# The expert stage of a four-layer kernel: next rows turned ahead of the down products, one load of the expert number, loops written out

## Chip, core and metric

The kernel runs on one core of one Trainium2 chip. The metric is the device time of one launch in microseconds (us), the median of the runs of one kernel. An execution with the hardware profiler on gives a span (first to last instruction of the program) and its own device time beside it.

## What is computed

Four layers over x of 4 x 512 rows of 256 numbers, float32; each adds the layer norm of its result to its input. The second layer is a mixture of experts, and the change lies in it:

```python
def moe(x):                                   # x: 2048 x 256, normed
    logits = x @ router_w.T                   # 8 experts
    topk_vals, topk_ids = top_k(logits, 1)
    xs = x * sigmoid(topk_vals)
    for e in range(8):                        # only the rows whose id is e count
        routed += where(topk_ids == e, (silu(xs @ wg_e) * (xs @ wu_e)) @ w_down_e, 0)
    shared = (silu(x @ sg) * (x @ su)) @ shared_down
    return routed + shared                    # then x = x + layernorm(...)
x = x + layernorm(delta_attention(layernorm(x)))
x = x + layernorm(moe(layernorm(x)))
x = x + layernorm(linear_attention(layernorm(x)))
x = x + layernorm(layernorm(x) @ (weight * scale).T + bias)
```

Gate and up weights of an expert are one matrix of 256 x 1024, down weights 512 x 256.

## The kernel before

Each engine has its own hand-written list of instructions in `sandwich`; counting semaphores order them, and an engine works through its own list strictly in order. The first layer takes some 880 us of the span. Then x1 is made, normed, and routed: DVE finds each row's expert and its place, scales the rows (L881) and POOL scatters them (L541) by 16 indirect DMAs into `xs_d` in DRAM, sorted by expert and padded to whole tiles of 128 rows.

The expert stage then works on tiles of 128 rows. There are `NT` = 16 tiles for the shared expert and `JOBS` = 23 for the routed ones. `EARLY` = 6 shared tiles (n = 0 to 5) come first, while rows are scattered; then 23 routed tiles (n = 6 to 28); then the other 10 shared ones (n = 29 to 38, called late tiles here, t = 6 to 15), while POOL gathers the routed results (L556) and DVE adds them up and norms them (`x2_work`, L924).

A tile n goes through these steps. Its 256-wide rows lie in `xrow` (two buffers): of a shared tile DVE writes them (`norm_row`, L807), of a routed one a DMA in SyncE's queue brings them (`load_rows`, L430). TensorE transposes them with two transposes (`turn_row`, L1584, instructions at L1589), ScalarE copies them to `xj` (`row_turned`, L1212, at L1217). TensorE forms gate and up products, eight matmuls of 512 columns (`gate_up`, L1597, at L1605). ScalarE takes silu (L1226), DVE multiplies (`hidden`, L820, at L823). TensorE transposes the hidden rows with four transposes (`turn_hidden`, L1611, at L1617), ScalarE copies them (L1230), and TensorE forms the down products, eight matmuls of 256 columns (`down`, L1620, at L1626). ScalarE copies the result out, to `shared` (L1234) or to `yj` (L1256), and POOL stores a routed one to DRAM (`store_y`, L544).

These are interleaved over tiles. Per step TensorE does: hidden transposes of n-1, gate and up products of n, down products of n-1, row transposes of n+1. ScalarE does: copy of the hidden columns of n-1, silu of n, copy of the down result of n-1, copy of the rows of n+1. In the late tiles a pair of finished x2 tiles is transposed as well (`turn_x2`, L1696, at L1703) and copied by ScalarE (L1283) from t = 11 on; DVE there does, per tile: `norm_row` of t+1, `hidden` of t, and then a piece of `x2_work`, which waits for gathers and for POOL's powers (L514), which stand behind the 16 gathers in POOL's queue.

The expert of a routed tile is a number in SBUF. `expert(j)` (L1662) loads it into a register of TensorE's queue; each of `gate_up` and `down` calls it for itself, so there are two loads for each tile. Most of the routed tiles run in hardware loops of two tiles (`Fori`) on TensorE, ScalarE, DVE, SyncE and POOL; the last three are written out, and so are the late tiles. The first routed step, whose order matters below, reads:

```python
            turn_hidden(EARLY - 2, 0)
            gate_up(EARLY - 1, 1, E)
            down(EARLY - 2, 0, E)
            turn_sorted(0, 0, 16)
```

The functions follow as they stand in the profiled kernel.

Of the kernel before, what the change touches and what calls it, by code (L numbers as in the profile page):

```python
# [5 lines left out]
P = 128  # L6
# [3 lines left out]
NJ = S // P  # L10
# [80 lines left out]
def sandwich(nc, dram, out):  # L91
    with ExitStack() as ctx:
# [285 lines left out]
        def _(sp):  # L378
# [51 lines left out]
            def load_rows(j, par):  # L430

                sp.wait_ge(x_turned, j + EARLY - 1)
                sp.dma_start(xrow[:, par], xs_d[ds(j * P, P), :]).then_inc(xs_loaded[par], 16)

            with sp.Fori(0, JOBS // 2) as pair:
                load_rows(pair * 2, 0)
                load_rows(pair * 2 + 1, 1)
            load_rows(JOBS - 1, 0)
# [20 lines left out]
        def _(pool):  # L459
# [84 lines left out]
            def store_y(j, par):  # L544
                pool.wait_ge(y_out, j + EARLY + 1)
                pool.dma_start(ys_d[ds(j * P, P), :], yj[:, par]).then_inc(y_stored[par], 16)

            with pool.Fori(0, JOBS // 2) as pair:
                store_y(pair * 2, 0)
                store_y(pair * 2 + 1, 1)  # L550
            store_y(JOBS - 1, 0)
# [14 lines left out]
        def _(dve):  # L566
# [240 lines left out]
            def norm_row(u, t, par):  # L807

                if not (isinstance(u, int) and u < 2):

                    dve.wait_ge(x_turned, u - 1)
                dve.tensor_scalar(xrow[:, par], x1[:, ds(t, 1)].rearrange("p a d -> p (a d)"),
                                  lnm[:, ds(t + 4 * NJ, 1), 0], lnr[:, ds(t + 4 * NJ, 1)],
                                  ALU.subtract, ALU.mult).then_inc(xrow_ready, 1)
# [80 lines left out]
            with dve.Fori(0, JOBS // 2) as pair:  # L895
                for par in range(2):
                    hidden(pair * 2 + (EARLY + par), par)
# [135 lines left out]
        def _(act):  # L1033
# [178 lines left out]
            def row_turned(u, par):  # L1212
                act.wait_ge(x_turned, u + 1)
                if not (isinstance(u, int) and u < 2):
# [17 lines left out]
            def give_shared(n, t):  # L1232
                act.wait_ge(down_done, n + 1)
                act.copy(shared[:, ds(t, 1)].rearrange("p a d -> p (a d)"), mflat[1][:, 0:D]).then_inc(y_out, 1)  # L1234
# [3 lines left out]
            with act.Fori(0, (EARLY - 2) // 2) as pair:  # L1238
                for par in range(2):
                    n = pair * 2 + (par + 1)  # L1240
                    turned_hidden(n - 1, par)
                    silu(n, 1 - par)
                    give_shared(n - 1, n - 1)
                    row_turned(n + 1, par)
            for n in (EARLY - 1, EARLY):
                turned_hidden(n - 1, (n - 1) % 2)
                silu(n, n % 2)
                give_shared(n - 1, n - 1)
                row_turned(n + 1, (n + 1) % 2)

            def give_routed(j, par, stored):
                act.wait_ge(down_done, j + (EARLY + 1))
                if stored is not None:
# [4 lines left out]
            def routed_tile(pair, par):  # L1258
                n = pair * 2 + (EARLY + par + 1)
                turned_hidden(n - 1, par)  # L1260
                silu(n, 1 - par)
                give_routed(pair * 2 + par, par, None if isinstance(pair, int) else pair * 16)
                row_turned(n + 1, par)

            for par in range(2):
                routed_tile(0, par)
            with act.Fori(1, (JOBS - 1) // 2 - 1) as pair:
                for par in range(2):
                    routed_tile(pair, par)
            for j in range(JOBS - 2, JOBS + 1):  # L1270
                n = EARLY + j
                turned_hidden(n - 1, (n - 1) % 2)
                silu(n, n % 2)
                give_routed(j - 1, (j - 1) % 2, 16 * ((j - 1) // 2))
                row_turned(n + 1, (n + 1) % 2)
# [41 lines left out]
        def _(pe):  # L1317
# [266 lines left out]
            def turn_row(u, par):  # L1584
                if not (isinstance(u, int) and u < 2):

                    pe.wait_ge(xj_copied, u - 1)
# [4 lines left out]
            def turn_norm(u, par):  # L1592

                pe.wait_ge(xrow_ready, u + 1 - JOBS if isinstance(u, int) and u >= LATE else u + 1)
                turn_row(u, par)

            def gate_up(n, par, e):  # L1597

                pe.wait_ge(xj_copied, n + 1)
                if not (isinstance(n, int) and n < 2):  # L1600

# [9 lines left out]
            def turn_hidden(n, par):  # L1611
                pe.wait_ge(h_ready, n + 1)
                if not (isinstance(n, int) and n == 0):

# [5 lines left out]
            def down(n, par, e):  # L1620
                pe.wait_ge(hT_copied, n + 1)
                if not (isinstance(n, int) and n == 0):

# [29 lines left out]
            for par in range(2):  # L1653
                shared_tile(par + 1, par)
            with pe.Fori(1, (EARLY - 2) // 2) as pair:
                for par in range(2):
                    shared_tile(pair * 2 + (par + 1), par)
# [13 lines left out]
            gate_up(EARLY - 1, 1, E)  # L1671
            down(EARLY - 2, 0, E)
            turn_sorted(0, 0, 16)
            pe.wait_ge(experts_loaded, 32 * E)
            turn_hidden(EARLY - 1, 1)
            gate_up(EARLY, 0, expert(0))
            down(EARLY - 1, 1, E)
            turn_sorted(1, 1, 16)
            with pe.Fori(0, (JOBS - 1) // 2 - 1) as pair:
                for par in range(2):  # L1680
                    j = pair * 2 + (par + 1)
                    turn_hidden(j + (EARLY - 1), par)
                    gate_up(j + EARLY, 1 - par, expert(j))
                    down(j + (EARLY - 1), par, expert(j - 1))
                    turn_sorted(j + 1, par, pair * 16 + 32)
            for j in range(JOBS - 2, JOBS + 1):
                n = EARLY + j
                turn_hidden(n - 1, (n - 1) % 2)
                gate_up(n, n % 2, expert(j) if j < JOBS else E)
                down(n - 1, (n - 1) % 2, expert(j - 1))  # L1690
                if j + 1 < JOBS:
                    turn_sorted(j + 1, (j + 1) % 2, 16 * ((j + 1) // 2 + 1))
                else:
                    turn_norm(n + 1, (n + 1) % 2)

# [12 lines left out]
            for t in range(EARLY + 1, NT + 1):  # L1708
# [6 lines left out]
                down(n - 1, (n - 1) % 2, E)  # L1715
                if t + 1 < NT:
# [3 lines left out]
                    turn_norm(n + 1, (n + 1) % 2)  # L1720
            for p in range(NT - EARLY - X2_LAG + 1, NT // 2):
# [91 lines left out]
```

## Time and profile before

| | |
|---|---|
| median of 3 runs | 1294.73 us (1294.21 to 1296.16) |
| the profiled execution's own time | 1295.68 us |
| its span | 1293.7 us |
| mean granted clock of TensorE | 0.97 of full speed |
| TensorE busy (matmuls) | 1193.0 us, 92% |
| DVE busy | 759.0 us, 59% |
| ScalarE busy | 609.8 us, 47% |
| GpSimd (POOL) busy | 224.7 us, 17% |
| DMA | 50.13 MB, 39 GB/s on average |

PE is TensorE's matmuls and PEld its weight loads, ACT is ScalarE, SP is SyncE; L1605 is line 1605 of the kernel. Busy times overlap between engines, so they don't add up to the span. Matmuls are pipelined: the records of two neighbours overlap, so distances from start to start tell more than lengths. A letter q behind an engine (SPq) is its queue's own instructions, such as register steps. "issue" in a chain is time in which the profile shows nothing that was waited for.

### The profile page before, as it was taken

To read this page: it belongs to the slowest core of one execution; us is meant where nothing else is said; L and a number is where in the kernel's file an instruction comes from. 1 tells how busy PE (TensorE), PEld (TensorE's weight loads), DVE (VectorE), ACT (ScalarE), POOL (GpSimd) and SP (SyncE) were. 2 spreads that over 40 slices of the span, in tenths; PEclk is the share of its full clock that TensorE was granted. 3 is DMA by queue.
4 is the path that set the end of the run, shared out by engine and by line. 5 is a ranking of instruction groups with operands and counts; after the bars stand their busy time and mean duration, and the time that the engine had idled before them with its cause. 6 is when DMAs were issued, how large, how long until landed. Compare 5 with 4: busy or idle time off the path is not lost.

```text
span 1293.7 us, 22628 instructions
## 1 busy us (share of the span) xinstructions
PE 1193.0 (92%) x7444; PEld 888.3 (69%) x7445; DVE 759.0 (59%) x2122; ACT 609.8 (47%) x1479; POOL 224.7 (17%) x247
## 2 busy tenths in 40 slices
PE   5999999999999999999999999986999999987884
PEld 3677787777877887678777688775655555654543
DVE  5675764767666676576665666849511111285687
ACT  3565754756556566475565655742222222322010
POOL 4211110111111111111111111103130000521111
PEclk9999999999999999999999999987799999988998
DMA  8000000000000000000000000115811110211012
GB/s 280 13 6 8 14 2 14 13 1 14 1 13 14 1 14 1 14 13 1 15 5 9 15 1 1 29 37 199 301 66 45 45 41 32 73 42 58 0 33 65
DMA packets 44219, 50.13 MB, mean 39 GB/s; under 512 B 3448, under 2 KB 39936, under 8 KB 44000
## 3 DMA queue, kind: packets, MB, share of 16 engines
q1 hardware_dynamic: 41488, 41.57, 9.8%
q0 software_dynamic: 2640, 7.21, 1.7%
q8 instruction: 74, 1.21, 0.4%
q14 instruction: 17, 0.14, 0.0%
HBM read 36.45 MB, written 12.32 MB: 38 GB/s over the span
## 4 chain that ended last, share of the span: by engine, by line
PE 81%; DVE 7%; issue 5%; POOL 3%; ACT 2%; DMA 2%; SPq 0%; POOLq 0%; ACTq 0%; DVEq 0%
PE work L1358 18%; PE work L1440 9%; PE work L1605 9%; PE work L1373 9%; PE readp L1455 7%; PE memp L1477 6%; PE work L1418 5%; PE memp L1626 4%; PE work L1396 3%; PE work L1385 2%; PE work L1406 2%; PE work L1428 2%; PE memp L1751 1%; POOL Y L556 1%; DVE arena L753 1%
## 5 line engine op out<-in xcount | busy, mean ns | idle before, releaser
L1358 PE MATMUL work<-arena,wqkv 128*128 128x512 f32 x512 | 252.0, 617 | 15.2 <-issue 14.0
L493 POOL TENSOR_TENSOR arena<-arena,ones_s 128x512 f32<-128x512 f32 x128 | 132.5, 1042 | 681.0 <-ACT arena L1065 562.5
L1097 ACT COPY mem<-memp 128x258 f32<-128x258 f32 x224 | 73.0, 378 | 181.9 <-PE memp L1477 134.9
L1086 ACT ACTIVATE arena<-readp,rden 64x128 f32<-64x128 f32 x448 | 138.3, 357 | 41.2 <-DVE rden L634 36.6
L1605 PE MATMUL work<-arena 128*128 (+1 forms) x312 | 147.0, 615 | 7.1 <-ACT arena L1217 6.3
L1358 PEld LDWEIGHTS work<-arena,wqkv 128*128 128x128 f32 x512 | 88.8, 193 | 89.6 <-issue 80.2
L640 DVE SCALAR_TENSOR_TENSOR delta<-readp,rden,arena 64x128 f32<-64x128 f32 x384 | 134.5, 350 | 9.6
L1455 PEld LDWEIGHTS readp<-mem,arena 128*128 128x128 f32 x896 | 114.8, 193 | 31.3 <-issue 28.7
L634 DVE RECIPROCAL rden<-readp 128x2 f32<-128x2 f32 x224 | 38.0, 170 | 154.7 <-PE readp L1455 149.9
L823 DVE TENSOR_TENSOR arena<-arena,work 128x512 f32<-128x512 f32 x39 | 26.8, 687 | 168.9 <-ACT arena L1226 168.9
L1373 PE MATMUL work<-wqkv,arena 128*128 128x128 f32 x1024 | 124.9, 275 | 0.0
L1455 PE MATMUL readp<-mem,arena 128*128 128x129 f32 x896 | 120.0, 277 | 1.8 <-ACT mem L1097 1.8
L1373 PEld LDWEIGHTS work<-wqkv,arena 128*128 128x128 f32 x1024 | 119.5, 192 | 0.5 <-issue 0.5
L1440 PE MATMUL work<-arena 128*128 128x256 f32 x512 | 117.9, 389 | 0.7 <-ACT arena L1125 0.7
L1440 PEld LDWEIGHTS work<-arena 128*128 128x128 f32 x512 | 114.7, 306 | 0.9 <-ACT arena L1125 0.9
L1065 ACT COPY arena<-work 128x512 f32<-128x512 f32 x128 | 73.8, 589 | 83.4 <-PE work L1358 83.2
L1605 PEld LDWEIGHTS work<-arena 128*128 128x128 f32 x312 | 57.4, 194 | 73.7 <-issue 68.7
L699 DVE SCALAR_TENSOR_TENSOR arena<-arena 128x256 f32<-128x256 f32 x192 | 92.5, 510 | 7.4 <-POOL arena L493 5.6
L1226 ACT ACTIVATE arena<-work 128x512 f32<-128x512 f32 x39 | 23.3, 597 | 129.7 <-PE work L1605 129.7
L1051 ACT COPY arena<-work 128x512 f32<-128x512 f32 x128 | 74.1, 593 | 12.2 <-PE work L1385 11.3
L1072 ACT ACTIVATE arena<-work 128x512 f32<-128x512 f32 x128 | 75.9, 608 | 0.7
L1477 PE MATMUL memp<-delta,arena 64*128 64x129 f32 x768 | 69.3, 299 | 7.2 <-DVE delta L640 7.2
(165 smaller groups left out, 1664.2 us busy)
## 6 DMA issues: line engine op xcount, KB each, us to landing
arena<-in_L_ffn_w_gate_up_dram SPq DMA_DIRECT2D x8, 1024.0 KB, 14.2
arena<-in_L_ffn_w_down_dram SPq DMA_DIRECT2D x8, 512.0 KB, 12.4
arena<-rows_by_expert SPq DMA_DIRECT2D x23, 128.0 KB, 2.0
outputs_by_expert<-arena POOLq DMA_DIRECT2D x23, 128.0 KB, 2.0
arena<-in_L_attn_x_dram SPq DMA_DIRECT2D x4, 512.0 KB, 6.0
wqkv<-in_L_attn_Wq_dram SPq DMA_DIRECT2D x16, 128.0 KB, 2.5
wqkv<-in_L_attn_Wk_dram SPq DMA_DIRECT2D x16, 128.0 KB, 2.7
wqkv<-in_L_attn_Wv_dram SPq DMA_DIRECT2D x16, 128.0 KB, 2.9
```

Of the source, the lines that this page charges most:

```text
L493: pool.tensor_tensor(plus1[:, qk], raw[:, qk, g], ones_s[:].to_broadcast([P, S]), ALU.add).then_inc(plus1_done[c], 1)
L640: ins = dve.scalar_tensor_tensor(out=delta[o, p, 0:DK], in0=readp[r][k, p, 0:DK], scalar=rden[k, i % 2, b:b + 1], in1=vb[o, n.par, g, jj + ...
L699: ins = dve.scalar_tensor_tensor(out=a, in0=a, scalar=1.0, in1=x, op0=ALU.min, op1=ALU.max)
L1051: act.copy(dst, w).then_inc(freed[k], 1)
L1072: act.activation(sigma_places(1 - n.par, g, qk), like(work[k][:], qk), ACT.Exp).then_inc(freed[k], 1)
L1086: ins = act.activation(fromm[o, g % 2, jj + p], readp[r][o, p, 0:DK], ACT.Copy, scale=rden[o, i % 2, b:b + 1])
L1358: ins = pe.matmul(w[:], wqkv[:, m, qk, x], xT[:, x, g], start=(x == 0), stop=(x == DC - 1))
L1373: ins = pe.matmul(w[:, j * P:(j + 1) * P], xT[:, c, g, j * P:(j + 1) * P], wqkv[:, m, 2, c], start=(c == 0), stop=(c == DC - 1))
L1440: ins = pe.matmul(w[:, 0:D], tokens[:, c], wo[:, c], start=(c == 0), stop=(c == H - 1))
L1455: ins = pe.matmul(readp[r][:, p, 0:MEM], sqk[:, n.par, g, 2 * (jj + p) + r], mem[:, 2 * r + p, 0:MEM], start=True, stop=True)
L1477: ins = pe.matmul(memp[r][:, p, 0:MEM], skt[own(r), n.par, g, jj + p], rhs, start=(i == 0 and p == 0), stop=False, skip_group_check=True)
L1605: ins = pe.matmul(work[2 * par + half][:], xj[:, par, c * P:(c + 1) * P], wgu[:, e, c, half * F:(half + 1) * F] if isinstance(e, int) else ...
```

## The change

Three things are done in the expert stage.

1. On TensorE the row transposes of tile n+1 stand between the gate and up products of n and the down products of n-1, in early, routed and late tiles. On ScalarE the copy of these rows stands ahead of the copy of the down result.
2. TensorE loads the expert number once for a tile, behind the gate and up products of the tile before, and keeps it for both uses.
3. The hardware loops of the stage on all five queues are written out as Python loops, so that tile numbers, semaphore counts and addresses are constants, except the address of the expert's weights.

```diff
 # SyncE
-                sp.dma_start(xrow[:, par], xs_d[ds(j * P, P), :]).then_inc(xs_loaded[par], 16)
-            with sp.Fori(0, JOBS // 2) as pair:
-                load_rows(pair * 2, 0)
-                load_rows(pair * 2 + 1, 1)
-            load_rows(JOBS - 1, 0)
+                sp.dma_start(xrow[:, par], xs_d[j * P:(j + 1) * P, :]).then_inc(xs_loaded[par], 16)
+            for j in range(JOBS):
+                load_rows(j, j % 2)
 # POOL
-            with pool.Fori(0, JOBS // 2) as pair:
-                store_y(pair * 2, 0)
-                store_y(pair * 2 + 1, 1)
-            store_y(JOBS - 1, 0)
+            for j in range(JOBS):
+                store_y(j, j % 2)
 # DVE
-            with dve.Fori(0, JOBS // 2) as pair:
-                for par in range(2):
-                    hidden(pair * 2 + (EARLY + par), par)
+            for n in range(EARLY, LATE - 1):
+                hidden(n, n % 2)
 # ScalarE
-            with act.Fori(0, (EARLY - 2) // 2) as pair:
...
-            for n in (EARLY - 1, EARLY):
+            for n in range(1, EARLY + 1):
                 turned_hidden(n - 1, (n - 1) % 2)
                 silu(n, n % 2)
+                row_turned(n + 1, (n + 1) % 2)
                 give_shared(n - 1, n - 1)
-                row_turned(n + 1, (n + 1) % 2)
...
-            with act.Fori(1, (JOBS - 1) // 2 - 1) as pair:
-                for par in range(2):
-                    routed_tile(pair, par)
-            for j in range(JOBS - 2, JOBS + 1):
+            for j in range(1, JOBS + 1):
                 n = EARLY + j
                 turned_hidden(n - 1, (n - 1) % 2)
                 silu(n, n % 2)
+                row_turned(n + 1, (n + 1) % 2)
                 give_routed(j - 1, (j - 1) % 2, 16 * ((j - 1) // 2))
-                row_turned(n + 1, (n + 1) % 2)
...
-                give_shared(n - 1, t - 1)
                 if t + 1 < NT:
                     row_turned(n + 1, (n + 1) % 2)
+                give_shared(n - 1, t - 1)
 # TensorE
             def shared_tile(n, par):
                 turn_hidden(n - 1, par)
                 gate_up(n, 1 - par, E)
+                turn_norm(n + 1, par)
                 down(n - 1, par, E)
-                turn_norm(n + 1, par)
...
             turn_hidden(EARLY - 2, 0)
             gate_up(EARLY - 1, 1, E)
+            turn_sorted(0, 0, 16)
             down(EARLY - 2, 0, E)
-            turn_sorted(0, 0, 16)
             pe.wait_ge(experts_loaded, 32 * E)
-            turn_hidden(EARLY - 1, 1)
-            gate_up(EARLY, 0, expert(0))
-            down(EARLY - 1, 1, E)
-            turn_sorted(1, 1, 16)
-            with pe.Fori(0, (JOBS - 1) // 2 - 1) as pair:
-                for par in range(2):
-                    j = pair * 2 + (par + 1)
-                    turn_hidden(j + (EARLY - 1), par)
-                    gate_up(j + EARLY, 1 - par, expert(j))
-                    down(j + (EARLY - 1), par, expert(j - 1))
-                    turn_sorted(j + 1, par, pair * 16 + 32)
-            for j in range(JOBS - 2, JOBS + 1):
+            last, this = E, expert(0)
+            for j in range(JOBS + 1):
                 n = EARLY + j
                 turn_hidden(n - 1, (n - 1) % 2)
-                gate_up(n, n % 2, expert(j) if j < JOBS else E)
-                down(n - 1, (n - 1) % 2, expert(j - 1))
+                gate_up(n, n % 2, this)
+                later_one = expert(j + 1) if j + 1 < JOBS else E
                 if j + 1 < JOBS:
                     turn_sorted(j + 1, (j + 1) % 2, 16 * ((j + 1) // 2 + 1))
                 else:
                     turn_norm(n + 1, (n + 1) % 2)
+                down(n - 1, (n - 1) % 2, last)
+                last, this = this, later_one
...
                 if t - EARLY >= X2_LAG:
                     turn_x2(t - EARLY - X2_LAG)
-                down(n - 1, (n - 1) % 2, E)
                 if t + 1 < NT:
                     if t - EARLY > X2_LAG:
                         pe.wait_ge(x2T_copied, t - EARLY - X2_LAG)
                     turn_norm(n + 1, (n + 1) % 2)
+                down(n - 1, (n - 1) % 2, E)
```

## Rows read from the trace of the kernel before

**Rows 1.** the page, engines' shares of the chain that ended last
```profile
PE 81%; DVE 7%; issue 5%; POOL 3%; ACT 2%; DMA 2%; SPq 0%; POOLq 0%; ACTq 0%; DVEq 0%
```

**Rows 2.** chain of waits in order of time (start, us, what), one tile
```profile
994.51 0.39 ACT arena L1217
...
995.05 3.69 PE work L1605 x8
```

**Rows 3.** timeline, all engines, same boundary (start, length, engine, line)
```profile
992.24 1.89 PE L1626 MATMUL memp<-arena 128*128 x8
...
992.44 0.60 ACT L1226 ACTIVATE arena<-work 128x512 f32<-128x512 f32 x1 [3.33 <-PE work L1605]
993.07 0.69 DVE L823 TENSOR_TENSOR arena<-arena,work 128x512 f32<-128x512 f32 x1 [5.61 <-ACT arena L1226]
...
993.97 0.38 PE L1589 MATMUL readp<-ident,arena 128*128 128x128 f32 x2
```

**Rows 4.** timeline of TensorE, first and last routed gate products, and next
```profile
957.14 3.27 PE L1605 MATMUL work<-arena 128*128 x7 [0.44 <-ACT arena L1217]
...
1096.00 3.69 PE L1605 MATMUL work<-arena 128*128 x8 [0.18 <-ACT arena L1217]
...
1102.16 3.70 PE L1605 MATMUL work<-arena 128*128 128x512 f32 x8
```

**Rows 5.** timeline of TensorE, first shared tiles and first sorted rows
```profile
923.82 0.63 PE L1617 MATMUL memp<-ident,arena 128*128 128x128 f32 x4 [1.27 <-DVE arena L823]
924.28 3.60 PE L1605 MATMUL work<-arena 128*128 128x512 f32 x8
927.72 1.89 PE L1626 MATMUL memp<-arena 128*128 128x256 f32 x8
929.45 0.38 PE L1589 MATMUL readp<-ident,arena 128*128 128x128 f32 x2
929.67 0.60 PE L1617 MATMUL memp<-ident,arena 128*128 128x128 f32 x4
...
955.83 0.44 PE L1589 MATMUL readp<-ident,arena 128*128 128x128 f32 x2 [1.18 <-DMA arena<-rows_by_expert]
```

**Rows 6.** instructions of one line, L1663, whole run (duration min/median/max ns)
```profile
L1663 PEldq TENSOR_LOAD <-arena x46: 297/302/496, 955.9 to 1102.2; - x46
```

**Rows 7.** chain of waits in order of time, first load of sorted rows
```profile
953.07 0.44 issue
...
953.80 1.98 DMA arena<-rows_by_expert
955.78 0.04 issue
```

**Rows 8.** TensorE by stretch: length, busy, granted clock, DMA share, GB/s
```profile
953.00:957.00 4.00, 2.52 (x14) 1.00 0.23 68
...
1136.00:1141.40 5.40, 5.36 (x11) 0.50 0.14 49
1141.40:1143.00 1.60, 1.60 (x5) 0.99 0.00 0
```

**Rows 9.** timeline, all engines, from the last store to late tile 11
```profile
1108.29 0.54 POOL L546 DMA_DIRECT2D outputs_by_expert<-arena  x1 [5.25 <-ACT arena L1256]
...
1135.58 0.41 DVE L812 TENSOR_SCALAR arena<-arena 128x256 f32<-128x256 f32 x1
...
1136.04 0.69 PE L1589 MATMUL readp<-ident,arena 128*128 128x128 f32 x2 [3.80 <-DVE arena L812]
```

**Rows 10.** timeline, all engines, one period of the late shared tiles
```profile
1149.52 0.60 PE L1703 MATMUL readp<-ident,Y 128*128 128x128 f32 x4
...
1150.35 0.69 DVE L823 TENSOR_TENSOR arena<-arena,work 128x512 f32<-128x512 f32 x1 [0.56 <-ACT arena L1226]
...
1155.98 0.41 DVE L812 TENSOR_SCALAR arena<-arena 128x256 f32<-128x256 f32 x1
1156.12 0.60 PE L1703 MATMUL readp<-ident,Y 128*128 128x128 f32 x4
```

More of the change, by code:

```diff
@@ L545, in store_y @@
                 pool.wait_ge(y_out, j + EARLY + 1)
-                pool.dma_start(ys_d[ds(j * P, P), :], yj[:, par]).then_inc(y_stored[par], 16)
-            with pool.Fori(0, JOBS // 2) as pair:
-                store_y(pair * 2, 0)
-                store_y(pair * 2 + 1, 1)
-            store_y(JOBS - 1, 0)
+                pool.dma_start(ys_d[j * P:(j + 1) * P, :], yj[:, par]).then_inc(y_stored[par], 16)
+            for j in range(JOBS):
+                store_y(j, j % 2)
             pool.wait_ge(y_stored[0], 16 * ((JOBS + 1) // 2))
@@ L807, in norm_row @@
             def norm_row(u, t, par):
-                if not (isinstance(u, int) and u < 2):
+                if u >= 2:
                     dve.wait_ge(x_turned, u - 1)
-                dve.tensor_scalar(xrow[:, par], x1[:, ds(t, 1)].rearrange("p a d -> p (a d)"),
-                                  lnm[:, ds(t + 4 * NJ, 1), 0], lnr[:, ds(t + 4 * NJ, 1)],
+                dve.tensor_scalar(xrow[:, par], x1[:, t], lnm[:, t + 4 * NJ, 0:1], lnr[:, t + 4 * NJ:t + 4 * NJ + 1],
                                   ALU.subtract, ALU.mult).then_inc(xrow_ready, 1)
@@ L1213, in row_turned @@
                 act.wait_ge(x_turned, u + 1)
-                if not (isinstance(u, int) and u < 2):
+                if u >= 2:
                     act.wait_ge(x_used, u - 1)
@@ L1233, in give_shared @@
                 act.wait_ge(down_done, n + 1)
-                act.copy(shared[:, ds(t, 1)].rearrange("p a d -> p (a d)"), mflat[1][:, 0:D]).then_inc(y_out, 1)
+                act.copy(shared[:, t], mflat[1][:, 0:D]).then_inc(y_out, 1)
             silu(0, 0)
-            with act.Fori(0, (EARLY - 2) // 2) as pair:
-                for par in range(2):
[L1240 to L1244, printed above, removed]
-            for n in (EARLY - 1, EARLY):
+            for n in range(1, EARLY + 1):
                 turned_hidden(n - 1, (n - 1) % 2)
                 silu(n, n % 2)
+                row_turned(n + 1, (n + 1) % 2)
                 give_shared(n - 1, n - 1)
-                row_turned(n + 1, (n + 1) % 2)
             def give_routed(j, par, stored):
                 act.wait_ge(down_done, j + (EARLY + 1))
-                if stored is not None:
+                if stored:
                     act.wait_ge(y_stored[par], stored)
                 act.copy(yj[:, par], mflat[1][:, 0:D]).then_inc(y_out, 1)
[L1258 to L1263, printed above, removed]
-            for par in range(2):
-                routed_tile(0, par)
-            with act.Fori(1, (JOBS - 1) // 2 - 1) as pair:
-                for par in range(2):
-                    routed_tile(pair, par)
-            for j in range(JOBS - 2, JOBS + 1):
+            for j in range(1, JOBS + 1):
                 n = EARLY + j
@@ L1584, in turn_row @@
             def turn_row(u, par):
-                if not (isinstance(u, int) and u < 2):
+                if u >= 2:
                     pe.wait_ge(xj_copied, u - 1)
@@ L1592, in turn_norm @@
             def turn_norm(u, par):
-                pe.wait_ge(xrow_ready, u + 1 - JOBS if isinstance(u, int) and u >= LATE else u + 1)
+                pe.wait_ge(xrow_ready, u + 1 - JOBS if u >= LATE else u + 1)
                 turn_row(u, par)
@@ L1599, in gate_up @@
                 pe.wait_ge(xj_copied, n + 1)
-                if not (isinstance(n, int) and n < 2):
+                if n >= 2:
                     pe.wait_ge(h_ready, n - 1)
@@ L1612, in turn_hidden @@
                 pe.wait_ge(h_ready, n + 1)
-                if not (isinstance(n, int) and n == 0):
+                if n:
                     pe.wait_ge(hT_copied, n)
@@ L1621, in down @@
                 pe.wait_ge(hT_copied, n + 1)
-                if not (isinstance(n, int) and n == 0):
+                if n:
                     pe.wait_ge(y_out, n)
@@ L1649, in shared_tile @@
                 gate_up(n, 1 - par, E)
+                turn_norm(n + 1, par)
                 down(n - 1, par, E)
-                turn_norm(n + 1, par)
[L1653 to L1657, printed above, removed]
+            for n in range(1, EARLY - 1):
+                shared_tile(n, (n - 1) % 2)
             jobi_i = jobi.bitcast(mybir.dt.int32)
```

1 line of the change is left out of this document (removed).

## The prediction

> **What bounds the kernel now.** I began with the shares of the page's chain [rows 1]: TensorE is 81% of the chain that ended last, so a wait of TensorE in the expert stage is time. The same chain in order of time shows what a routed tile consists of [rows 2]: after the eight down products comes ScalarE's copy of the next rows (L1217, ends at 994.90) and only then the next gate and up products at 995.05. The timeline of that boundary [rows 3] says why: silu is over at 993.04, but the rows are transposed behind the down products, from 993.97, and ScalarE first copies out the down result (L1256). DVE's product (L823) ends at 993.76, before the transposes of the hidden rows could start in any order. There are 23 routed tiles, whose gate products start from 957.14 to 1096.00 [rows 4]: 138.86 / 22 = 6.312 us a tile. The next one starts at 1102.16, 6.16 later.
>
> What a tile costs when TensorE waits for nothing is in the timeline of the first shared tiles [rows 5], as tile 1 already had its rows: gate and up products 924.28 to 927.72 (3.44), down 1.73, two row transposes 0.22, four hidden transposes and the start of the next products 0.46 (923.82 to 924.28). Sum 5.85 us. So 0.46 us of 6.312 is a wait.
>
> **The change, part by part. Order of the step.** Rows of tile n+1 are now transposed between the gate/up products of n and the down products of n-1, and ScalarE copies them before the down result. In the frame of [rows 3]: products of the gates end at the issue of the down products, 992.24; rows until 992.46; silu ends at 993.04 and the copy of the rows at 993.42; down until 994.19; hidden transposes may start, since DVE is done at 993.76 (0.43 of margin); next gates at 994.65, and their rows were copied 1.2 us earlier. Nothing that I find waits, so a tile costs 5.85. 22 periods x 0.462 = -10.16 us; the period behind them, 6.16 to 5.85, -0.31.
>
> **Expert number.** 46 loads of 0.302 us [rows 6] become 23. Today one stands behind the wait for DVE's product, beside ScalarE's copy, and covers nothing: 0. It must move for the above, though: with it in place TensorE's queue would need load and arithmetic after 993.76 (0.30 for the load, and 0.15 for one register step, more than the 0.43 of margin if nothing overlapped). Now it stands behind the gate products' issue, with 3.44 us of array work ahead. I cost it at 0; its bounds are 0 and 0.45 us a tile, nearest to 0 because the second load stands just there today and the down products follow the gates without a gap (992.24).
>
> **Written out loops.** In SyncE's queue the first load of sorted rows stands behind a loop head: the chain has 0.44 us at L435 from 953.07 on and the load's start at 953.80 [rows 7]. I take -0.6, bounds 0 and -0.73. POOL's last store was outside its loop already: 0. The DMAs keep their number, sizes and queues; a load of rows still follows the transposes two tiles ahead, 11.7 us against 2.0 to land. DVE's part only loses loop steps under TensorE's cover: 0. More code has to be fetched; the written-out tiles of before show no gap for it (6.16), so 0, and a rival below.
>
> **The start pays.** Tile 5's step now waits for the first sorted rows (DMA, 955.78 in [rows 7]) ahead of down(4), and today that product is done while TensorE waits. Tiles 1 to 5 also end earlier: 924.28 + 4 x 5.85 + 3.44 = 951.1, some 951.5 with tile 2's hidden product behind the 16 row scalings of DVE. Routing and scatter on DVE and POOL don't hang on it, so rows come at 955.2: TensorE pauses 3.7 us, before 1.18 (the idle time at 955.83 in [rows 5]). At full clock the first routed gates start at 955.24 + 0.22 + 1.73 + 0.46 = 957.65, today at 957.14: +0.5. But the clock: it was 1.00 behind the pause of 1.18 us, and 0.50 behind one of 3.8 us before 1136.04, until 1141.4, 5.4 us after work began again [rows 8, 9]. 5.4 us at 1.2 GHz in place of 2.4 lose 2.7; I take 2.6, bounds 0 and 3.4, nearest to the pause of 3.8. Start: +3.1.
> The Trainium skill, TensorE: Matmul & The Clock Gate, section "Why this matters for your kernels", asks that pauses between bursts of matmuls be kept short; it speaks against this order. By its rule the clock falls here and the sum stays as it is; without it, with the clock up, the sum would be 2.6 less.
>
> **The hand-over.** The last routed result is copied out after rows and down, 0.22 later in its tile. So POOL's last store (1108.29) comes at -10.16 - 0.31 + 3.1 + 0.22 = -7.15, and with it the 16 gathers on POOL and the release of DVE, which is what the chain follows: 1108.29 -> L812 at 1135.58 -> TensorE at 1136.04 [rows 9]. All of that shifts by -7.15.
>
> **The late shared tiles.** TensorE waits there for the normed rows of tile 11 (L812). Today down(9) is done in the wait; now it stands behind those rows: +1.73, and at either clock, as the slow stretch costs its 2.7 us in both kernels. The four periods after it are 6.60 (1149.52 to 1156.12, [rows 10]) and could be 5.85 + 0.44 for the pair's transposes = 6.29. DVE doesn't allow all of it: from the hidden product (1150.35) to the end of the next rows' norm (1156.39) it works 6.04 without a pause, and TensorE now asks for these rows right behind the gates. Writing the two as a loop (rows ready at product + 6.04, product at gates + 0.83, gates at rows + 5.83) it settles at about 6.37: 4 x -0.23 = -0.9. Behind this, order and waits are as before: 0, but each stretch at either clock level may fall anew, which I put at +-1.
>
> **Sum.** +3.1 - 10.16 - 0.31 + 0.22 + 1.73 - 0.9 = -6.3 us, against the profiled execution's 1295.68 (span 1293.7, 2.0 around it): 1289.4. That execution lies 0.95 above the median of the runs, 1294.73; for the median: 1288.4.
>
> **Rivals.** (a) *The clock stays up* behind the 3.7 us pause: -8.9, 1285.8. For it: the pause lies between one that kept the clock and one that didn't. Against: it is much nearer to the latter. 0.15. (b) *TensorE's queue is the bound*: address steps or the load are late behind the wait for DVE's product, so that a tile costs 6.1: 22 x 0.25 = 5.5 us are not won, 1293.9, no change. Against: the margin of 0.43 plus 0.44 of transposes, and register steps of 0.15. 0.07. (c) *Code fetch, slower than before.* The 23 routed tiles ran twice through one piece of code; now each is new. If a tile began with a stall like SyncE's 0.44 us at its loop head [rows 7] in TensorE's queue, uncovered, 23 x 0.44 = +10.1: 1298.5. It decides from 0.27 us a tile on (6.3 / 23). Against: the queue runs ahead under 3.44 us of gate products, and the tile at 1096.00 to 1102.16, written out, has no such gap. 0.04. (d) *The wait wasn't the rows*: the change does nothing to the period, which stays 6.26 as in the tiles outside the loop, while start and late tiles pay: 1294.73 + 3.1 + 0.22 + 1.73 - 1.1 = 1298.7. Against it is the plain row of [rows 2], with L1217 ending 0.15 before the gates. 0.02.
> The Trainium skill, same page, section "Part 4: PE-mode transpose", gives a transpose about 275 ns in a kernel. In [rows 5] four of them take 0.46, 0.115 each, start to start; taken one behind the other, six would make the unstalled tile 6.8 us, more than the tile of before, so the row decides.
>
> **How the numbers follow.** Forecast 0.72 at 1288.4, its own range 1286.7 to 1290.3 from the bounds of clock, loop head and late tiles. 8 in 10 takes in (a) and a part of the way to (b): 1285.0 to 1291.8. A measurement of this kernel can tell 0.2% (2.6 us) from no change. Faster by more than that, under 1292.1: 0.72 + 0.15 + a part of (b) = 0.89; within: 0.06; slower: 0.05.
>
> **What would show it.** Right: gate products 5.85 us apart over the routed tiles, the rows' copy (L1217) far ahead of them; row transposes between gates and down; a pause of 3.7 us before the first sorted rows with a clock of 0.5 behind it, and down(4) there; a TensorE pause of 7 us (before 3.8) ahead of tile 11, with down(9) behind it; late periods between 6.29 and 6.45. Wrong: gates preceded by waits for DVE (L823) or by TensorE's own queue, periods above 6.0, SyncE's first load no earlier, or a clock of 1.0 through the start.

## The result, and the profile after

The changed kernel took 1288.32 us (median of 11 runs, 1283.75 to 1290.41) against 1295.12 (median of 11 runs, 1294.21 to 1300.05). The ratio is 0.9942, 95% interval 0.9929 to 0.9955: 0.6% faster. The forecast was 1288.4. The profiled execution has a span of 1286.2 us, 7.5 less than before.

The shares of the chain that ended last, from the page after, answer to [rows 1]:

```profile
PE 83%; DVE 7%; issue 4%; POOL 3%; DMA 1%; ACT 1%; SPq 0%; POOLq 0%; DVEq 0%; ACTq 0%
```

TensorE has more of the chain and ScalarE 1% in place of 2%, as it should be when the copies of the rows have left it. The boundary between two routed tiles, all engines, answers to [rows 3] (lines have moved: row transposes are L1560, their copy L1209, gates and up L1575, down L1594, hidden transposes L1586, DVE's product L817, its norm of the rows L807, silu L1218, pair transposes L1661):

```profile
985.76 0.38 PE L1560 MATMUL readp<-ident,arena 128*128 128x128 f32 x2
...
986.45 0.37 ACT L1209 COPY arena<-readp 128x256 f32<-128x256 f32 x1
986.59 0.69 DVE L817 TENSOR_TENSOR arena<-arena,work 128x512 f32<-128x512 f32 x1 [5.13 <-ACT arena L1218]
...
987.70 0.60 PE L1586 MATMUL memp<-ident,arena 128*128 128x128 f32 x4
...
988.14 3.60 PE L1575 MATMUL work<-arena 128*128 x8
```

The rows are transposed right behind the gates at 985.76, before the down products, and copied by 986.82. DVE's product ends at 987.28, 0.42 ahead of the hidden transposes. The gates at 988.14 name no wait. TensorE's lines further on in the same trace answer to [rows 4] and [rows 9]:

```profile
1087.08 3.60 PE L1575 MATMUL work<-arena 128*128 x8
...
1092.90 3.60 PE L1575 MATMUL work<-arena 128*128 128x512 f32 x8
...
1128.35 0.69 PE L1560 MATMUL readp<-ident,arena 128*128 128x128 f32 x2 [8.57 <-DVE arena L807]
1128.83 3.62 PE L1594 MATMUL memp<-arena 128*128 128x256 f32 x8
...
1136.82 0.60 PE L1661 MATMUL readp<-ident,Y 128*128 128x128 f32 x4
...
1143.07 0.60 PE L1661 MATMUL readp<-ident,Y 128*128 128x128 f32 x4
...
1162.46 0.60 PE L1661 MATMUL readp<-ident,Y 128*128 128x128 f32 x4
```

The 23rd routed gates start at 1087.08. From tile 7's at 964.86 (below) these are 21 periods of 5.820 us; before, the same 21, from 963.47 to 1096.00, took 6.311 each. The pause ahead of late tile 11 is 8.57 us (3.80 before), with down(9) behind it at 1128.83, and four late periods take 1162.46 - 1136.82 = 25.64 us, 6.41 each, with steps of 6.25 and 6.57 in turn. The two lines of the kernel before that these are set against are tile 7's gates and the end of tile 11's gates (the next step's start):

```profile
963.47 3.70 PE L1605 MATMUL work<-arena 128*128 x8 [0.25 <-ACT arena L1217]
...
1142.91 0.60 PE L1703 MATMUL readp<-ident,Y 128*128 128x128 f32 x4
```

The start, TensorE's timeline, answers to [rows 5]:

```profile
946.57 3.60 PE L1575 MATMUL work<-arena 128*128 128x512 f32 x8
953.75 0.69 PE L1560 MATMUL readp<-ident,arena 128*128 128x128 f32 x2 [3.58 <-DMA arena<-rows_by_expert]
954.23 3.62 PE L1594 MATMUL memp<-arena 128*128 128x256 f32 x8
...
958.50 4.14 PE L1575 MATMUL work<-arena 128*128 x8
...
964.86 3.60 PE L1575 MATMUL work<-arena 128*128 x8
```

down(4) at 954.23 stands behind the first sorted rows and takes 3.4 us; the pause before is 3.58. By stretches (columns as in [rows 8]) the clock was up in the first part of the pause, then at half speed until about 959.6. Tile 6's gates still began in it (964.86 is 6.36 behind 958.50, 0.54 more than a period), and the next ones are at full pace:

```profile
950.20:952.70 2.50, 0.00 (x0) 1.00 0.18 57
952.90:959.50 6.60, 5.75 (x16) 0.50 0.17 54
```

The chain of waits at the same place answers to [rows 7]: the scattered rows land at 951.57 and the load starts at 951.59, with no loop head between.

```profile
949.16 2.41 DMA rows_by_expert<-Y,arena
...
951.59 2.12 DMA arena<-rows_by_expert
```

The loads of the expert number are 23, where [rows 6] had 46:

```profile
L1628 PEldq TENSOR_LOAD <-arena x23: 296/301/501, 953.9 to 1081.1; - x23
```

One stretch nobody had forecast is in the chain at the hand-over. The last store takes 3.46 us to land, 2.0 before, and the first gather starts 3.72 us behind the store's start, 2.27 before ([rows 9] has that store at 1108.29).

```profile
1099.15 3.46 DMA outputs_by_expert<-arena
...
1102.87 1.02 POOL Y L552
```

### How stretches are compared

All the work ahead of the expert stage is the same in all kernels here, and yet tile 1's gates start anywhere between 916.25 and 925.13 us in the twelve traces. That alone moves a run by several us. So the experiments are also read by stretches of their profiled executions, each worked out from start times of the timeline, in us:

```
                 rows in    to gates 7   period   store to   gather to   to next   stage
                            (start)      7 to 28  gather     gates 15    layer
before            31.54       7.64       6.311      2.28       58.66      18.41    259.91
changed           30.49      11.11       5.820      3.72       59.59      18.30    254.06
changed again     30.40       9.61       5.820      3.10       59.21      18.31    251.46
e1 old order      30.36       7.60       6.260      3.60       57.61      18.40    257.87
e2 two loads      30.29       9.67       6.005      2.27       59.19      18.30    254.55
e7 SyncE loop     31.62      10.50       5.820      2.27       58.40      18.30    251.93
e3 start old      30.36       8.75       5.820      3.69       59.85      18.29    251.80
e8 start filled   30.28       8.26       5.820      2.27       59.02      18.30    248.98
e4 late old       30.40       9.94       5.820      3.63       57.59      18.30    250.71
e5 both old       30.29       7.26       5.820      3.47       58.33      18.31    248.50
e6 both, filled   30.43       7.26       5.820      3.48       56.37      18.30    246.69
e9 x2 later       30.42       7.25       5.820      3.26       50.45      22.39    244.61
```

"Rows in" is from tile 1's gates to the transposes of the first sorted rows; "to gates 7" from there to tile 7's gates; "gather to gates 15" from the first gather to the end of tile 15's gates (their start + 3.44); "to next layer" from the start of tile 15's gates to the first projection of the next layer (so these two overlap by 3.44); "stage" from tile 1's gates to that projection. Each row is one trace.

### The profile page after: what moved, and what is told of

It is laid out like the page before. It is cut to its first block, busy times and chain, and to the rows that moved or that the text cites. A ratio compares the mean times of both kernels' runs of the same rounds, so it can differ in the third digit from the quotient of the medians.

```text
span 1286.2 us, 22168 instructions
## 1 busy us (share of the span) xinstructions
PE 1185.2 (92%) x7444; PEld 888.6 (69%) x7444; DVE 758.8 (59%) x2122; ACT 610.6 (47%) x1479; POOL 224.7 (17%) x247
## 3 DMA queue, kind: packets, MB, share of 16 engines
q0 software_dynamic: 2640, 7.21, 1.7%
## 4 chain that ended last, share of the span: by engine, by line
PE 83%; DVE 7%; issue 4%; POOL 3%; DMA 1%; ACT 1%; SPq 0%; POOLq 0%; DVEq 0%; ACTq 0%
PE work L1330 18%; PE work L1412 9%; PE work L1345 9%; PE work L1575 8%; PE readp L1427 7%; PE memp L1449 6%; PE work L1390 5%; PE memp L1594 4%; PE work L1368 3%; PE work L1357 2%; PE work L1378 2%; PE work L1400 2%; PE memp L1709 1%; POOL Y L552 1%; PE memp L1586 1%
## 5 line engine op out<-in xcount | busy, mean ns | idle before, releaser
L1575 PE MATMUL work<-arena 128*128 (+1 forms) x312 | 142.5, 600 | 0.0
L817 DVE TENSOR_TENSOR arena<-arena,work 128x512 f32<-128x512 f32 x39 | 26.8, 687 | 160.8 <-ACT arena L1218 160.8
L1575 PEld LDWEIGHTS work<-arena 128*128 128x128 f32 x312 | 57.3, 194 | 57.5 <-issue 57.1
L1594 PE MATMUL memp<-arena 128*128 (+1 forms) x312 | 77.4, 393 | 0.2 <-ACT arena L1222 0.2
L1218 ACT ACTIVATE arena<-work 128x512 f32<-128x512 f32 x39 | 23.3, 597 | 112.2 <-PE work L1575 112.2
```

The costliest lines, as they stand in the source:

```text
L1575: ins = pe.matmul(work[2 * par + half][:], xj[:, par, c * P:(c + 1) * P], wgu[:, e, c, half * F:(half + 1) * F] if isinstance(e, int) else ...
L1594: ins = pe.matmul(mflat[1][:, 0:D], hcol[:, par, k * P:(k + 1) * P], wdn[:, e, k] if isinstance(e, int) else wdn_flat[:, ds(e * (FC * D) + ...
```

## Experiments

Each kernel is the changed one with the edit shown.

**e1, the order undone.** On TensorE and ScalarE, early, routed and late tiles:

```diff
+                down(n - 1, (n - 1) % 2, last)
                 if j + 1 < JOBS:
                     turn_sorted(j + 1, (j + 1) % 2, 16 * ((j + 1) // 2 + 1))
...
-                down(n - 1, (n - 1) % 2, last)
```

> The changed kernel with only the order undone: rows transposed behind the down products and copied behind the down result, in all tiles; loops stay written out and the expert number is loaded once. Theory (the order is the gain): the wait for ScalarE's copy of the rows is back, a routed tile takes 6.16 to 6.26 us in place of 5.82, the pause ahead of the first sorted rows is short and the clock stays up; against the kernel before only the loop head of SyncE (-0.8) and 0.05 to 0.15 us for each of 22 tiles are left: 1291.0 to 1293.2. Rival (written-out loops and the single load are the gain): tiles of 5.8 us and 1288.3 or less.

1290.01 us, ratio 0.9962 (0.9947 to 0.9978): 1.0 us below the range that the theory gave for the total. In the profiled execution the gates of tile 1 are 5.95 us earlier than before. The boundary in its timeline:

```profile
986.58 0.38 PE L1560 MATMUL readp<-ident,arena 128*128 128x128 f32 x2
...
986.80 0.60 PE L1586 MATMUL memp<-ident,arena 128*128 128x128 f32 x4
...
987.05 0.38 ACT L1209 COPY arena<-readp 128x256 f32<-128x256 f32 x1
...
987.58 3.70 PE L1575 MATMUL work<-arena 128*128 x8 [0.18 <-ACT arena L1209]
```

The wait for the copy of the rows (L1209, ends 987.43) is back, and the period is 6.260: single load and written-out loops give 0.05 us a tile, the order 0.44 (the two parts of that 0.05 are not separated). The pause at the start is 0.38 us. The late resume, from tile 11's rows to the end of its gates, is shorter than before, 5.83 us against 6.87, because less of it is at half speed (see e4):

```profile
1129.09 0.69 PE L1560 MATMUL readp<-ident,arena 128*128 128x128 f32 x2 [5.11 <-DVE arena L807]
...
1134.92 0.60 PE L1661 MATMUL readp<-ident,Y 128*128 128x128 f32 x4
```

By the period the theory holds and the rival's 5.8 doesn't. The stage takes 257.87, so of the 5.85 us that the changed kernel wins there, 2.0 are won without the order (1.2 of it ahead of the first rows), and the order wins 9.2 in its 21 periods and gives more than half of it back, mostly at its two ends. (The 2.0 holds 1.0 by less time at half speed behind the late pause and a hand-over that is 1.3 longer.)

**e2, two loads of the number, each ahead of its use.**

```diff
-                gate_up(n, n % 2, this)
-                later_one = expert(j + 1) if j + 1 < JOBS else E
+                gate_up(n, n % 2, expert(j) if j < JOBS else E)
...
-                down(n - 1, (n - 1) % 2, last)
+                down(n - 1, (n - 1) % 2, expert(j - 1) if j else E)
```

> The changed kernel with two loads of the expert number for each tile, each just ahead of its use, the new order kept. Theory (the load must leave the place behind the wait for DVE's product): from that product's end to the first gate weights TensorE's queue needs about 0.95 us, and the array is free after 0.86 us, so a tile takes 5.90 to 6.0 us and the whole 1290 to 1292. Rival (the load is hidden wherever it stands): tiles of 5.82 us, 1288.3.

1290.13 us, ratio 0.9963 (0.9944 to 0.9982); period 6.005.

```profile
986.44 0.69 DVE L817 TENSOR_TENSOR arena<-arena,work 128x512 f32<-128x512 f32 x1 [5.30 <-ACT arena L1218]
...
987.56 0.60 PE L1586 MATMUL memp<-ident,arena 128*128 128x128 f32 x4
...
988.06 3.69 PE L1575 MATMUL work<-arena 128*128 x8
```

From the end of DVE's product (987.13) to the gates are 0.93 us, and the gates stand 0.50 behind the hidden transposes in place of 0.44; they also lose their overlap with the transposes (3.53 to the next step, 3.44 in the changed kernel). So the load has to leave this place: loading once and ahead is worth 0.185 us a tile, 3.9 us over 21 tiles. The rival is out by the period; the total agrees with the theory's 1290 to 1292.

**e7, SyncE's loads in a loop again.**

```diff
-            for j in range(JOBS):
-                load_rows(j, j % 2)
+            with sp.Fori(0, JOBS // 2) as pair:
+                load_rows(pair * 2, 0)
+                load_rows(pair * 2 + 1, 1)
+            load_rows(JOBS - 1, 0)
```

> The changed kernel with SyncE's loads of sorted rows in a hardware loop again. Theory: the first load starts 0.77 us later (0.79 behind the landing of the scattered rows, as before, and not 0.02), and all behind it moves along: +0.8, 1289.1. Rival (the loop head was only time in which the queue would have waited anyway): 1288.3.

1288.31 us, ratio 0.9948 (0.9930 to 0.9966). The total is the rival's number, but it can't tell 0.8 us from none; the chain can:

```profile
951.25 2.41 DMA rows_by_expert<-Y,arena
...
953.71 0.44 issue
...
954.44 2.10 DMA arena<-rows_by_expert
```

The load starts 0.78 us behind the landing (951.25 + 2.41), 0.02 in the changed kernel, and "rows in" is 31.62, 1.1 to 1.3 more than in every kernel without the loop. Of this 0.77 is the head. Another 0.3 to 0.4 lies in POOL's scatter: from the start of its first indirect DMA to that of its last are 19.65 us here and 19.67 in the kernel before, the two with SyncE's loop, and 19.25 to 19.33 in the ten traces without it. How the loop reaches POOL no run shows. The theory holds in the trace for this step. In the stage time it is covered by a shorter hand-over (2.27 against 3.72) and by less time at half speed behind both pauses (10.50 against 11.11, 58.40 against 59.59).

**e3, tile 5 in the old order** (ScalarE's copies to match):

```diff
-            turn_sorted(0, 0, 16)
             down(EARLY - 2, 0, E)
+            turn_sorted(0, 0, 16)
```

> The changed kernel with the old order in tile 5 alone, so that down(4) is done while TensorE waits for the first sorted rows. Theory (the start pays for the order): down(4) (1.73) leaves the path and ScalarE's copy (about 0.4) comes back onto it, the pause falls from 3.58 to 1.85 us; -1.3 if the clock still falls, -3.7 if it stays up: 1284.6 to 1287.0. Rival (the start costs nothing, as later tiles catch up): 1288.3.

1283.06 us, ratio 0.9908 (0.9885 to 0.9932), below the expected range. In the profiled execution the pause is 1.74 us, and the clock fell just behind the first transposes of sorted rows (TensorE's timeline, then by stretches):

```profile
955.49 0.44 PE L1564 MATMUL readp<-ident,arena 128*128 128x128 f32 x2 [1.74 <-DMA arena<-rows_by_expert]
```

```profile
956.20:959.40 3.20, 2.94 (x7) 0.50 0.13 41
```

The profiled execution is the slowest of the six (1287.95 us), so this trace does not show the kernel at its median. Whether the clock stayed up in the faster ones, as the theory's lower figure assumes, is not shown.

**e8, the order kept, the pause filled.** Two rounds of down products into the place that down(4) then overwrites:

```diff
+            pe.wait_ge(hT_copied, EARLY - 1)
+            pe.wait_ge(y_out, EARLY - 2)
+            for k in list(range(FC)) * 2:
+                pe.matmul(mflat[1][:, 0:D], hcol[:, 0, k * P:(k + 1) * P], wdn[:, E, k],
+                          start=(k == 0), stop=(k == FC - 1))
             turn_sorted(0, 0, 16)
```

> The changed kernel, its order untouched, with two rounds of down products (3.46 us, into the place that down(4) then overwrites) ahead of the wait for the first sorted rows. Theory: the pause of 3.58 us shrinks to about 0.1, the granted clock stays 1.00 and the stretch behind it takes 2.6 us less: 1285.7. Rival (the fall of the clock at the start isn't the cost): 1288.3.

1284.44 us, ratio 0.9929 (0.9901 to 0.9956).

```profile
949.90 3.62 PE L1640 MATMUL memp<-arena 128*128 128x256 f32 x16
953.44 0.44 PE L1560 MATMUL readp<-ident,arena 128*128 128x128 f32 x2
...
961.70 1.88 PE L1575 MATMUL work<-arena 128*128 x4
```

```profile
953.44:959.16 5.72, 5.72 (x23) 1.00 0.09 29
```

The first row is the filling (16 records, two for each of its eight products); the sorted rows follow with no pause, at a granted clock of 1.00. From the rows to tile 7's gates are 8.26 us, against 11.11 in the changed kernel, and the same work is done in the same order there, with the clock alone different: 2.85 us. That is close to half of the 5.8 us that the changed kernel works at half speed. In the second trace of the changed kernel, where the low stretch was half as long (3.4 us and not 6.8, of which it works 2.8), it is 9.61, 1.35 us. The rest of the start's price is order: 8.26 against 7.26 (e5 and e9, old order with the clock up), 1.0 us.

**e4, late tile 10 in the old order.**

```diff
+                if t == 10:
+                    down(n - 1, (n - 1) % 2, E)
                 if t + 1 < NT:
...
-                down(n - 1, (n - 1) % 2, E)
+                if t != 10:
+                    down(n - 1, (n - 1) % 2, E)
```

> The changed kernel with the old order in late tile 10 alone, so that down(9) is done while TensorE waits for the normed rows of tile 11. Theory: 1.6 us less, 1286.7, with the pause ahead of tile 11 shorter by 1.7 and the clock low behind it all the same. Rival (the DVE work behind it sets the time, so that it gives nothing): 1288.3.

1286.82 us, ratio 0.9935 (0.9913 to 0.9957).

```profile
1128.29 0.69 PE L1563 MATMUL readp<-ident,arena 128*128 128x128 f32 x2 [6.72 <-DVE arena L807]
...
1134.79 0.60 PE L1664 MATMUL readp<-ident,Y 128*128 128x128 f32 x4
```

Rows to end of gates takes 6.50 us (8.47 in the changed kernel), and "gather to gates 15" 57.59 against 59.59 and 59.21: 1.6 to 2.0 us. Not all of this is the order, since the clock is at half speed for 4.6 us of work here and for 5.3 in the changed kernel. Taking half of the time worked at half speed off each trace leaves the order alone, and then the traces agree: 6.50 - 2.31, 5.83 - 1.65 (e1), 6.87 - 2.70 (before) and 7.24 - 3.06 (e5) are all 4.18 with the old order, and the changed kernel, its second trace, e2, e3, e7 and e8 (7.21 to 8.77 us as they stand) all give 5.81 to 5.83 with the new one. So the order costs 1.64 us in this place, as the theory has it. Without this step e5 (58.33) and e7 (58.40) look as if it cost nothing.

**e5, both.** The edits of e3 and e4 together.

> Old order in tile 5 and in late tile 10, the new one in all others. Theory: both gains add, -1.6 and -1.3 to -3.7: 1283.0 to 1285.4. Rival (one of the two is absorbed behind it): 1285.5 to 1287.

1285.06 us, ratio 0.9931 (0.9903 to 0.9959), inside the theory's range; stage 248.50, which is 5.6 less than in the changed kernel's first trace and 3.0 less than in its second. The intervals of the two ratios overlap, so the totals alone don't show that it is faster; the stretches do.

**e6, both in the old order and repeated.** down(4) is formed twice, down(9) four times (`down` runs over its products `times` times; ScalarE's copies as in e5).

```diff
-            down(EARLY - 2, 0, E)
+            down(EARLY - 2, 0, E, 2)
...
-                    down(n - 1, (n - 1) % 2, E)
+                    down(n - 1, (n - 1) % 2, E, 4)
```

> As the kernel with the old order in tile 5 and late tile 10, and these two down products are formed twice and four times over into the same place, so that TensorE works through most of each pause (1.73 us more at the start, 5.2 us more in the late pause). Theory (the clock falls for the pause and costs 2.6 us each time): the granted clock is 1.00 behind both, and the time is 2.6 less than without the filling if the start kept its clock anyway, 5.2 less if not: 1278 to 1282. Rival (the clock follows something else, or the work behind the pause isn't bound by TensorE): no gain over that kernel, 1283 to 1285.4.

1279.72 us, ratio 0.9896 (0.9866 to 0.9926). Late pause in TensorE's timeline, and both stretches behind the pauses:

```profile
1114.10 7.07 PE L1601 MATMUL memp<-arena 128*128 128x256 f32 x32
1122.57 0.44 PE L1567 MATMUL readp<-ident,arena 128*128 128x128 f32 x2 [1.41 <-DVE arena L807]
...
1128.52 0.44 PE L1567 MATMUL readp<-ident,arena 128*128 128x128 f32 x2 [0.82 <-DVE arena L807]
```

```profile
952.08:957.80 5.72, 5.18 (x19) 1.00 0.08 23
1122.60:1127.10 4.50, 4.34 (x14) 1.00 0.13 42
```

The clock is 1.00 in both. But the stage gains 1.8 us over e5 and not 2.6: e5's clock had stayed up at the start anyway, and in the late tiles TensorE, now early, waits 0.82 us for DVE's rows at 1128.52. The theory holds for the clock; the late gain is cut by DVE.

**e9, DVE's work on the sums one tile later**, with tile 5 in the old order:

```diff
-        X2_FROM = 2
+        X2_FROM = 3
```

`X2_LAG` is `X2_FROM` + 3, so the transposes of the finished pairs begin a tile later too.

> Old order in tile 5, and DVE's work on the summed tiles (X2_FROM) begins one late tile later, so that DVE meets the wait for the gathers behind tile 10's hidden product and tile 11's rows, and not ahead of them. Theory (the late pause is idle time of TensorE that DVE's order makes): the pause of 7 to 8.6 us shrinks to 3 to 4 us and TensorE is a tile ahead; but one more step of DVE's work (4.4 us) follows the last tile, so that little is won: 1281 to 1284 against the 1283.1 of the kernel with the old order in tile 5. Rival (that step behind the last tile costs all and more): 1284 to 1287.

1277.61 us, ratio 0.9865 (0.9840 to 0.9891): without repeated work, 1.35% below the kernel before, and below the range that I expected. Its median and its stage time are the lowest of all (2.1 us less in the stage than e6), though its interval overlaps that of e6.

```profile
1117.37 3.60 PE L1579 MATMUL work<-arena 128*128 128x512 f32 x8
1123.26 0.44 PE L1564 MATMUL readp<-ident,arena 128*128 128x128 f32 x2 [2.29 <-DVE arena L807]
```

```profile
1123.30:1129.00 5.70, 5.70 (x22) 1.00 0.14 47
```

These are tile 11's gates and the rows of tile 12: the pause stands a tile later, is 2.29 us, and the clock stays at full speed behind it. "Gather to gates 15" falls by 9.1 us (a whole tile fewer behind DVE's release, and no slow stretch), and the step left behind the last tile costs 4.1 (22.39 against 18.30). My estimate had the second number about right (4.4) and the first one too small.

**The changed kernel again.**

> The changed kernel itself once more, beside the one above, to see which parts of its execution repeat. Theory: between tile 1's gate products and the projections of the next layer every stretch repeats within 0.3 us but two, the time from the last store to the first gather (2.3 or some 3.6 us) and the two stretches at the low clock (within 2.5 us); the total is 1288.3 within 2. Rival (the store's 3.46 us to land belong to the change): 3.6 us again.

1286.10 us (1278.16 to 1289.76), ratio 0.9947 (0.9927 to 0.9967). Its stretches repeat the first trace within 0.1 us except for the start (9.61 against 11.11), the hand-over (3.10 against 3.72) and the late resume (59.21 against 59.59). Its tile 1 began at 916.25, 7 us earlier, and its own time was 1278.16. The median is 2.2 us below 1288.3, so the expected total "within 2" was just missed. The hand-over of 3.10 us is neither of the two values expected; that it doesn't come with the written-out loops as such is shown by e2, e7 and e8, with 2.27.

## Why the prediction was right, and where it was not

Point by point, in the order of its sum; measured is the trace after against the trace before.

- **Order, -10.16 and -0.31.** Measured 21 x 0.491 = -10.3 over tiles 7 to 28, and 6.16 to 5.82 behind them, -0.34. The unstalled tile was read as 5.85 from [rows 5] and is 5.82. e1 shows that 0.44 of the 0.49 us a tile are the order's.
- **Expert number, 0.** Right as placed, and needed: e2. Rival (b) gave 6.1 us for a tile with the load late; with the load left in its old place it is 6.005.
- **Loops, -0.6 (counted within the start).** -0.77 at SyncE's load, and the scatter was 0.34 shorter (e7), which I had not thought of. Single load and TensorE's loops together had 0.05 us a tile that I had costed at nothing: e1.
- **The start, +3.1.** From tile 1's to tile 7's gates it is 39.19 before and 41.59 after, +2.40, with one period gained in it (0.49) and 0.43 by scattered rows that land earlier: +3.3 without these. The earlier landing was put at 0, but by e7 0.34 of it goes with SyncE's loop. The clock's part, taken as 2.6, is 2.85 by e8, but 1.35 in the other trace of the same kernel: its size was right for the first trace by luck.
- **Hand-over, +0.22.** Gates of tile 29 to the store: 6.13 to 6.25, +0.12. The step that missed stands right behind: I let store, landing and gathers shift as a block, and the first gather came 1.45 us later behind its store.
- **Late tiles, +1.73 and -0.9.** Row transposes to end of gates 6.87 to 8.47, +1.60, and 1.64 with the clock's part taken off both (e4); four periods 26.41 to 25.64, -0.77. The loop of DVE and TensorE was said to give 6.37 a period (its three terms add up to 12.70 for two, 6.35 each); measured 6.41.
- **What made up for the miss.** Tile 1's gates began 1.01 us earlier (924.28 to 923.27), the scattered rows landed another 0.43 earlier, and all behind the first projection took 0.66 less. I had put these at 0, the last at +-1. The first lies ahead of the change, and starts differ by 9 us between the traces; where the last comes from no run shows.

Sum over the trace: -1.01 + 2.40 - 10.31 - 0.34 + 0.12 + 1.45 + 1.60 - 0.77 - 0.66 = -7.5, as the span. So the mechanism and the terms of the order were right, one step (the hand-over behind the store) was missing, and in this pair of traces 2.1 us that I had also put at nothing, most of them from outside the change, cancelled it. That the median came within 0.1 us of the forecast is luck too: in the stage itself the forecast was -6.3, and the two traces of the changed kernel give -5.9 and -8.5 against the one trace before.

Of the rivals, (a) the clock staying up behind a pause of 3.6 us was seen in neither trace of the changed kernel (it fell in both, for 6.8 and 3.4 us), and (c) code fetch showed no stall at TensorE, whose gates name no wait. (It was ten rounds of two tiles that had run through the loop's code, 20 of the 23, not two rounds.) Rival (d) is out by e1. The granted clock behind the pause at the start was 0.50, and 1.00 once e8 had filled the pause; the price was 1.35 to 2.85 us. The Trainium skill, TensorE: Matmul & The Clock Gate, section "Why this matters for your kernels", advises against pauses of TensorE between bursts of matmuls; these traces agree. In e3 the clock fell behind a pause of 1.74 us as well, so there even a short pause was not safe, and the measurement decides.

## To carry to other kernels

Work that needs a round trip through another engine belongs ahead of a long product of the same engine, but at both ends of such a pipeline, where the inputs come late, the same order puts that product behind the wait: treat first and last steps apart (e3, e4). Before writing dummy work to keep a clock up, ask which engine's order makes the pause: moving DVE's work by one tile (e9) did better than filling both pauses (e6) by 2.1 us of stage time. And compare such kernels by stretches between two events, as totals here carry some 9 us of differences from ahead of the change; within a stretch behind a pause, take the time worked at half speed into account first (e4).

## What the runs showed that I had not expected

**The last store seems to wait for code at times.** In the records of the DMA packets each trace has at most one 16 KB packet of an instruction queue near the last store. Where it started 0.76 to 1.28 us behind the store's issue (the store's own packets start 1.11 behind it), the first gather came 3.1 to 3.7 us behind the store: the changed kernel both times, e1, e3, e4, e5, e6 and e9. Where there was none (e2, e7, e8) or it started 1.71 us behind (before), it came at 2.27 or 2.28. That is 12 of 12. In all eight slow ones the store's last two packets of 4 KB start within 0.02 us of that packet's end, 1.70 to 2.32 us behind the issue; in the other four all of the store's packets have ended by 1.64. The DMA view of the 4 us from the store on, changed kernel and e7 (40 slices, busy share of the 16 engines in tenths; packets, MB and share of a queue):

```profile
DMA  0000000009007897100000003000010000000000
...
q8 instruction: 1, 0.02, 2.5%
```

```profile
DMA  0000000000004997200000000000000000000000
```

In the first view the single digits behind the block, 3 and 1, are the store's last packets; e7 (second view) has no q8 and no such stragglers. No run took the packet away at will, so the cause is read from the match and not shown by a change. It costs up to 1.45 us. Long code alone doesn't bring it (e2 and e8 are written out too and don't have it), but both traces of the changed kernel do, so it may belong to this kernel's layout; that is open.

**A pause of 1.7 us can go either way.** The clock fell in e3 (pause 1.74, at half speed from 956.1 to 959.5) and stayed up in e5 (1.67) and e9 (1.79); for the rest, at these two places of the twelve traces, it fell in or behind each pause of 3.4 us or more and behind none of the shorter ones (0.38 to 2.29 us). So the price of a short pause is a chance of some 1.5 us ("to gates 7": 8.75 against 7.26) and not a fixed cost.
